# Two routed expert stages rebuilt: choices in the dense stage, answers scattered by choice, a wide shared expert, and addressed weights as the stationary side of the GLU up product

**Profile.** How to read it: one execution, slowest core, us unless ns; L and a number is a source line. 1 busy time by engine, 2 the same in 40 slices (tenths; PEclk the granted TensorE clock), 3 DMA queues, 4 the chain that set the end, 5 groups by cost and what they waited for, 6 DMA issues and landing times.

```text
span 1261.0 us, 20194 instructions
## 1 busy us (share of the span) xinstructions
PE 1043.7 (83%) x6385; PEld 654.6 (52%) x6386; DVE 600.2 (48%) x1130; ACT 410.1 (33%) x610; POOL 444.8 (35%) x485
## 2 busy tenths in 40 slices
PE   0698499899999999973766667548999999999996
PEld 0554256466666666641333233225677776767774
DVE  8846477754454455456334442247365333323231
ACT  0221466533333333330323331113265333333331
POOL 9400033333333333301456666411111244444432
PEclk9955699999999999985989999868899999999998
DMA  8300031135444444326763323241251122222221
GB/s 283 112 0 1 19 114 61 58 95 158 141 126 152 143 137 142 119 89 259 207 168 65 76 49 54 40 144 35 75 188 38 38 37 37 42 33 42 34 37 22
DMA packets 67833, 115.70 MB, mean 92 GB/s; under 512 B 9203, under 2 KB 40232, under 8 KB 67523
## 3 DMA queue, kind: packets, MB, share of 16 engines
q1 hardware_dynamic: 51747, 86.14, 22.6%
q0 software_dynamic: 15744, 22.56, 10.5%
q10 hardware_dynamic: 288, 6.29, 1.2%
HBM read 95.81 MB, written 19.14 MB: 91 GB/s over the span
## 4 chain that ended last, share of the span: by engine, by line
PE 61%; issue 11%; DMA 9%; DVE 8%; POOL 8%; ACT 2%; POOLq 1%; SPq 0%; DVEq 0%; ACTq 0%
PE ps L1487 13%; PE ps L1489 13%; PE ps L1488 13%; DMA residual_rows<-ybuf,idx_out 7%; PE ps L1482 5%; PE ps L1665 3%; PE ps L1667 3%; PE ps L1666 3%; POOL h L609 2%; POOL residual_rows L635 2%; PE ps L1721 2%; POOL xcur L618 2%; PE ps L1550 1%; DVE R L982 1%; PE ps L1581 1%
## 5 line engine op out<-in xcount | busy, mean ns | idle before, releaser
L609 POOL TENSOR_TENSOR h<-h,R 128x512 f32<-128x512 f32 x96 | 127.5, 1328 | 366.6 <-ACT h L785 257.3
L1487 PE MATMUL ps<-R 128*128 128x512 f16 (+1 forms) x448 | 156.9, 362 | 15.3 <-DVE R L1135 8.8
L1488 PE MATMUL ps<-R 128*128 128x512 f16 (+1 forms) x448 | 156.8, 361 | 0.0
L1489 PE MATMUL ps<-R 128*128 128x512 f16 (+1 forms) x448 | 156.7, 361 | 0.0
L862 ACT ACTIVATE h<-ps,unscale 128x1024 f32<-128x1024 f32 x55 | 61.4, 1117 | 233.9 <-PE ps L1489 233.9
L1159 DVE TENSOR_TENSOR h<-ps,h 128x512 f32<-128x512 f32 x96 | 66.1, 689 | 146.7 <-POOL h L609 146.7
L618 POOL DMA_INDIRECT xcur<-normed_rows,idx_in x94 | 94.7, 1007 | 100.3 <-POOL idx_in L614 71.5
L791 ACT ACTIVATE hT<-h 128x512 f16<-128x512 f32 x96 | 60.5, 630 | 195.6 <-DVE h L1159 186.0
L1487 PE MATMUL ps<-R,hT 128*128 (+1 forms) x440 | 119.9, 273 | 0.0
L1489 PE MATMUL ps<-R,hT 128*128 (+1 forms) x440 | 119.9, 272 | 0.0
L1488 PE MATMUL ps<-R,hT 128*128 (+1 forms) x440 | 119.8, 272 | 0.0
(11 more groups left out here) (264 smaller groups left out, 2034.6 us busy)
## 6 DMA issues: line engine op xcount, KB each, us to landing
R<-weights_by_expert SPq DMA_DIRECT2D x192, 128.0 KB, 3.0
spare<-in_w SPq DMA_DIRECT2D x48, 384.0 KB, 3.9
R<-in_w SPq DMA_DIRECT2D x30, 512.0 KB, 4.1
R<-in_wgu SPq DMA_DIRECT2D x32, 192.0 KB, 6.2
normed_rows<-R SPq DMA_DIRECT2D x8, 512.0 KB, 3.9
R<-in_w ACTq DMA_DIRECT2D x1, 4096.0 KB, 13.6
R<-in_wd SPq DMA_DIRECT2D x8, 384.0 KB, 6.3
spare<-in_w SPq DMA_DIRECT2D x6, 512.0 KB, 4.8
```

The costliest lines, as they stand in the source:

```text
L609: pool.tensor_tensor(s_gate[:, b], s_gate[:, b], combs[:, n % RING], ALU.mult).then_inc(m_comb, 1)
L1487: nc.tensor.matmul(out, a_hi, w_hi, start=start, stop=False)
L1488: nc.tensor.matmul(out, a_hi, w_lo, start=False, stop=False)
L1489: return nc.tensor.matmul(out, a_lo, w_hi, start=False, stop=stop)
```

**Timings so far.**

| | before |
|---|---|
| median of the runs | 1259.92 us |
| profiled execution, its span | 1262.74 us, 1261.0 us |
| PE busy | 1043.7 us (83%) |
| DVE / ACT / POOL busy | 600.2 / 410.1 / 444.8 us |
| chain that ended last: PE, issue, DMA, DVE, POOL | 61%, 11%, 9%, 8%, 8% |
| instructions | 20194 |

**Task.**

```python
# block 2: 16 experts of 192 units, computed for all tokens, weighted by the top 8
g = einsum('th,ehi->tei', x, w_gate); u = einsum('th,ehi->tei', x, w_up)
out = einsum('tei,eih->th', silu(g) * u * combine[:, :, None], w_down)
# block 3, on the normed rows: the best 2 of 8 experts of 256 units
logits = x @ gate_w.T; probs = softmax(logits); rw, sel = top_k(probs, 2); rw = rw / sum(rw)
for e in range(8):
    h = gelu(x @ w1[e].T) * (x @ w3[e].T)
    out = out + combine[:, e:e + 1] * (h @ w2[e].T)
# block 4, on rows normed again: a shared expert of 1024 units for all, and the best 2 of 8 like it
hs = gelu(x @ Ws1.T + bs1); acc = hs @ Ws2.T + bs2
h = gelu(einsum('btd,efd->btef', x, W1) + b1)
y = einsum('btef,edf->bted', h, W2) + b2
acc = (acc + einsum('bted,bte->btd', y, gates)) / sqrt(1 + 2 / 8)
```

**Change tried.** Six things change together. The second block's steps also carry, for the lots that are done, the norm (its reciprocal root by vector operations), fp16 rows, their transposes, the logits with weights in three bf16 parts, and the choice of two; in the same steps all weights of block 3 are scanned for their peak and split in two fp16 parts. The GLU stage reads fp16 rows fetched six tiles ahead and writes its answers to a row for each choice in HBM, with no add; block 4 sums them with X, which stays on the chip. In its up product each weight block is stationary, at an address from a register, and 128 tokens move; units come out transposed, so there is no transpose between the products. The shared expert runs in 4 lots of 512 tokens and 8 steps. Block 4's routing runs inside it. Its routed tiles keep their form, on rows fetched as fp16.

```diff
-                pool.wait_ge(t_y[i], t + 1)
-                if not (isinstance(u, int) and u == 0):
-                    pool.wait_ge(added[i], 16 * u)
...
-                pool.indirect_dma_start(out=res_d if i == 0 else out_d, out_offset=bass.IndirectOffsetOnAxis(ap=idx_out[:, b:b + 1], axis=0),
-                                        in_=ybuf[:, b, :], in_offset=None, compute_op=ALU.add).then_inc(added[i], 16)
...
+            for t in range(6):
+                fetch(0, t)
+            pool.wait_ge(dest_ok, 1)
+            for t in range(SLOT_TILES):
+                pool.wait_ge(g_y, t + 1)
+                pool.indirect_dma_start(out=y_d, out_offset=bass.IndirectOffsetOnAxis(ap=dest[:, t:t + 1], axis=0),
+                                        in_=glu_y[:, t % Y_RING], in_offset=None).then_inc(scattered[t % Y_RING], 16)
+                if t + 6 < SLOT_TILES:
+                    fetch(0, t + 6)
...
-                    if i == 0:
-                        w = pick_e(w13, e)
-                        for k in range(KC):
-                            ins = nc.tensor.matmul(ps[:, 2 * b, :], xT[:, k, :], w[:, k, :], start=(k == 0), stop=(k == KC - 1))
...
+            def glu_up(t):
+                pe.wait_ge(g_xT, t + 1)
+                if t >= 2:
+                    pe.wait_ge(g_h, t - 1)
+                w = at(w13, expert(t))
+                for j in range(4):
+                    out, units = ps[:, t % 2, j * P:(j + 1) * P], slice(j * P, (j + 1) * P)
+                    for k in range(KC):
+                        x_hi, x_lo = (x16T[:, t % 2, v, k, :] for v in range(2))
+                        nc.tensor.matmul(out, w[:, 0, k, units], x_hi, start=(j == 0 and k == 0), stop=False, skip_group_check=True)
+                        nc.tensor.matmul(out, w[:, 0, k, units], x_lo, start=False, stop=False, skip_group_check=True)
+                        ins = nc.tensor.matmul(out, w[:, 1, k, units], x_hi, start=False, stop=(k == KC - 1), skip_group_check=True)
+                ins.then_inc(g_up, 1)
+
+            def glu_down(t):
+                pe.wait_ge(g_low, t + 1)
+                if t >= 2:
+                    pe.wait_ge(g_y, t - 1)
+                w = at(w2c_blocks, pe.value_load(tmap_c[0:1, t:t + 1], min_val=0, max_val=w2c_high + E1 // 2 - 1))
+                for j in range(KC):
+                    ins = parts(ps[:, 6 + t % 2, 0:C], glu_hT[:, t % 2, 0, j, :], glu_hT[:, t % 2, 1, j, :], w[:, 0, j, :], w[:, 1, j, :], j == 0, j == KC - 1)
+                ins.then_inc(g_down, 1)
...
+            for t in range(SLOT_TILES):
+                glu_up(t)
+                if t + 2 < SLOT_TILES:
+                    glu_T(t + 2)
+                if t >= 2:
+                    glu_down(t - 2)
...
+            for t in range(SLOT_TILES):
+                gelu_glu(t)
+                if t >= 1:
+                    glu_units_hi(t - 1)
+                if t + 2 < SLOT_TILES:
+                    glu_rows(t + 2)
+                if t >= 2 and t % 3 != 2 and early < EARLY:
+                    early_hi(early)
+                    early += 1
...
+            for m in range(SHARED_STEPS):
+                shared_gate(m)
+                t = row_tile(m - 2)
+                if t is not None:
+                    shared_T(t)
+                t = row_tile(m - 3)
+                if t is not None:
+                    logits2(t)
+                if m == 23:
+                    rank(1)
+                if m == 28:
+                    learn_slots(1)
+                if m >= 2:
+                    shared_down(m - 2)
```

More of the change, by code:

```diff
@@ L369, in by_loop @@
[L369 to L375, removed]
+        dest_ok = sem("dest_ok")
+        r_done = [sem(f"r_done{i}") for i in range(2)]
+        g_in = [[sem(f"g_in{i}{b}") for b in range(4)] for i in range(2)]
+        g_T = sem("g_T"); g_xT = sem("g_xT"); g_up = sem("g_up"); g_act = sem("g_act"); g_h = sem("g_h"); g_hT = sem("g_hT")
+        g_high = sem("g_high"); g_low = sem("g_low"); g_down = sem("g_down"); g_y = sem("g_y")
@@ new lines, in token_mixers, with row_tile @@
+        scattered = [sem(f"scattered{b}") for b in range(Y_RING)]
+        added = sem("added")
+        y_in = [sem(f"y_in{g}") for g in range(LOTS)]
+        x3_ok = sem("x3_ok")
+        s_gate_ok = sem("s_gate_ok"); s_h = sem("s_h"); s_high = sem("s_high"); s_low = sem("s_low"); s_dn = sem("s_dn"); x4_ok = sem("x4_ok")
+        out_stored = sem("out_stored")
+        def row_tile(m):
+            for g, first in ((1, 1), (2, 7), (3, 14)):
+                if first <= m < first + LOT:
+                    return g * LOT + m - first
+            return None
@@ new lines, in out_store @@
+            def out_store(g):
+                sp.wait_ge(x4_ok, 2 * (g + 1))
+                sp.dma_start(out_d[g * WIDE:(g + 1) * WIDE].rearrange("(t p) c -> p t c", p=P), X[:, g * LOT:(g + 1) * LOT, :]).then_inc(out_stored, 16)
+            for t in range(LOT):
+                rows_store(1, t)
+            for m in range(SHARED_STEPS):
+                t = row_tile(m - 1)
+                if t is not None:
+                    rows_store(1, t)
+                if m == 9:
+                    sp.wait_ge(x3_ok, 2 * LOTS)
+                for q in late_pieces(m + 2):
+                    if q < STAGED_LATE:
+                        late_load(q)
+                if m == 26:
+                    sp.wait_ge(learnt_ok[1], 1)
+                    late_load(STAGED_LATE)
+                    late_load(STAGED_LATE + 1)
+                if m % HCD == 3 and m > HCD:
+                    out_store(m // HCD - 1)
@@ L532, in _ @@
+            for q in range(STAGED_LATE + 2, LATE):
+                late_load(q)
+            out_store(LOTS - 1)
+            sp.wait_ge(added, 16 * SLOT_TILES)
+            sp.wait_ge(spare_rows, 32)
         @block.gpsimd
@@ new lines, in _ @@
+            for stored in rows_stored[1]:
+                pool.wait_ge(stored, 16 * TILES // len(rows_stored[1]))
+            pool.wait_ge(tokens_ok[1], 1)
+            for t in range(4):
+                fetch(1, t)
+            pool.wait_ge(out_stored, 16 * LOTS)
+            for t in range(SLOT_TILES):
+                pool.wait_ge(g_y, SLOT_TILES + t + 1)
+                if t:
+                    pool.wait_ge(added, 16 * t)
+                pool.indirect_dma_start(out=out_d, out_offset=bass.IndirectOffsetOnAxis(ap=token[:, t:t + 1], axis=0),
+                                        in_=ybuf[:, t % 2, :], in_offset=None, compute_op=ALU.add).then_inc(added, 16)
+                if t + 4 < SLOT_TILES:
+                    fetch(1, t + 4)
@@ new lines, in _ @@
+            act.wait_ge(r_done[0], 1)
+            for t in range(2):
+                glu_rows(t)
+            early = 0
+            for t in range(SLOT_TILES):
[7 more added lines that the diff above has]
+                    early += 1
+            glu_units_hi(SLOT_TILES - 1)
@@ new lines, in _ @@
+            act.wait_ge(x3_ok, 2)
+            act.wait_ge(shared_bias_in, 16)
+            for t in range(LOT):
+                rows_hi(2, t)
+                if t:
+                    shared_home(t - 1)
+            shared_home(LOT - 1)
+            for m in range(SHARED_STEPS):
+                gelu_shared(m)
+                shared_hi(m)
+                t = row_tile(m - 1)
+                if t is not None:
+                    rows_hi(2, t)
+                t = row_tile(m - 2)
+                if t is not None:
+                    shared_home(t)
+                if m == 22:
+                    act.wait_ge(top_d[1], 1)
+                    nc.scalar.activation(ex1[:], ex1[:], ACT.Exp, scale=1 / TOKEN_SCALE).then_inc(top_e[1], 1)
+                for q in late_pieces(m):
+                    late_hi(q)
@@ L926, in _ @@
+            for t in range(SLOT_TILES):
+                gelu_wide(t)
+                if t:
+                    wide_hi(t - 1)
+            wide_hi(SLOT_TILES - 1)
         @block.vector
@@ new lines, in find_slots @@
+                link(nc.vector.tensor_tensor(place, rank, upto.rearrange("p e t -> p t e"), ALU.add))
+                for k in range(TOP1):
+                    last = nc.vector.tensor_tensor(pk[:, k], hot_all[:, k], place, ALU.mult)
+                link(last)
+                link(nc.vector.tensor_reduce(slot_f, pk[:], AX.X, ALU.add))
+                link(nc.vector.tensor_copy(slot[:], slot_f))
+                nc.vector.tensor_scalar(slot_p[:, 0], slot[:], P - 1, None, ALU.bitwise_and)
+                link(nc.vector.tensor_scalar(slot_p[:, 1], slot[:], P.bit_length() - 1, None, ALU.logical_shift_right))
@@ new lines, in _ @@
+            nc.vector.tensor_tensor(den[:], top[:, :, 1], top[:, :, 0], ALU.subtract).then_inc(top_d[0], 1)
+            find_slots(0)
+            learnings(0)
+            dve.wait_ge(top_e[0], 1)
+            link(nc.vector.tensor_scalar(mx[:], den[:], 1.0, None, ALU.add))
+            link(nc.vector.reciprocal(gate[:, 0, :], mx[:]))
```

(263 more changed lines are left out.)

1384 lines of the change are left out of this document (624 added, 760 removed).

**Estimate beforehand.** The prediction took matmul work to bound the dense stage and adds into residual rows, each waiting for the last, the GLU stage. Its terms, +20 - 14 - 53 - 5 - 25 = -77, gave 1183 us, range 1135 to 1230.

**After the run.** Slower: a run takes 9.5% more time than it did.

The kernel takes 1379.54 us, the median of 4 runs (1377.31 to 1381.76), for 1259.86 us before: a ratio of 1.0946, 95% interval 1.0924 to 1.0967. It is 9.5% slower. The forecast was 1183 us.

A forecast was written before the change was run, and what follows sets the result against it.

The forecast's parts named there:

- keep: Routed tiles of block 4: the 39 tiles keep their 6.9 us each, 269 us, a change of 0.
- The shared expert: Shared expert stage: 32 wide steps of 2.6 us with routing in between, 107 us for 132, so -25 us.
- The dense stage: Gated dense stage: routing of three lots moves in, with 12 tiles of transposes and small matmuls and longer vector work, +20 us.
- The GLU stage: Routed GLU stage: no waits between scatters, rows fetched six ahead, about 4.4 us a tile, 172 us for 225, -53.
- The way to the other side: Slower case: addressed weight loads cost 0.22 us each, shared stage loses its 25 us; near 1310 us, chance of slower 0.06.
- The chance of 0.06: Whole kernel: the chance given to it becoming slower, against 0.93 for faster and 0.01 for within 0.2%.
- Routing gap: Dense stage's end to first GLU up product: only the last lot's routing remains, 39 us for 53, -14.
- passage: Last GLU add to first shared expert product: 27 us for 32, -5.

**Why the prediction was wrong.**

The kernel got slower by 9.5%, and the prediction had forecast 6% faster. It counted the matmul engine's work, and left out the order in which the other engines' queues take theirs.

- **Main cause: the fetch of rows stands behind an answer's add on GpSimd's queue in the last stage.** The prediction said that the 39 routed tiles keep their 6.9 us each, since their matmuls don't change. They took 404.4 us for 289.3. In GpSimd's loop the fetch of tile t+4 comes after the add of tile t, which waits for that tile's answers; the rows then landed after the matmul engine had reached them, and it waited 88.6 us in 35 places. With the fetch put ahead of that wait and nothing else, the kernel took 1260.88 us for 1379.54, and the stage 283.6 us. A ring of four buffers was no lead of four tiles: the buffer of the fifth tile was free at 998.4 us, and the fetch into it started at 1036.62 us, behind that tile's add. The kernel before had its fetch ahead of the wait for answers, and its matmul engine never waited for fetched rows in this stage. The step that failed is "keep": the matmuls kept their form, but the order of fetch and add was turned round. The diff has the same order in the GLU stage's loop, and the last stage's was not followed.
- **The waits also cost clock.** The granted clock was 0.94 with them and 0.99 without. After 12 of the 35 waits the first matmuls ran at the lower level (eight transposes in 1.92 us for 1.04), and such a tile took some 11.2 us for 9.7, an estimated 18 us in all. So the reordering gave 120.8 us in the stage, more than the waits; some 14 us of it stay open. The Trainium skill, "TensorE: Matmul & The Clock Gate", section "HAM oscillation — how this bites in real kernels", says that a matmul loop which stalls for transfers between its tiles starts every one of them at the low clock. The trace agrees in part, with 12 of 35.
- **The shared expert: -25 us forecast, +39.6 measured.** Two things failed. What it cost before was taken as 132 us and is 117.6, read from the first product of its first tile (854.05 us) to that of the first routed tile (971.7). And the time after was taken as matmul work with routing in between, 107 us; it is 157.2, of which the engine is busy for 114.5 us at a granted clock of 0.87. The largest part was again order: each step's cut of the next lot's rows stood behind the cut of its units on ScalarE and VectorE, which waits for the matmul engine. With the rows first the wait for them fell from 24.0 to 1.2 us, the stage's gelus spanned 119.1 us for 146.6, and the kernel took 1355.28 us. Waits of 16 us for the routing and the units stay. Even with both orders mended the rebuild saves little engine work here: it is busy for 107.9 of 128 us, for 115.1 of 118 us before.
- **The dense stage: +20 forecast, +34.5 measured.** The direction was right and the term too small. From 178 us to its end the matmul engine is busy for 376.6 us for 361.9 (+15), at a granted clock of 0.98 for 1.00, and idle for 25 us for 5 (+20). 11.1 us of that are waits of the row transposes for the low part of rows on VectorE, 6.3 us waits for the gated units. The sum counted the added matmuls and too little for side work on a queue that the main chain passes. No run took this side work apart, so its split stays a reading of the trace.
- **The GLU stage came out right, in part by luck**: -52.1 us for -53, 4.3 to 4.4 us a tile. The end of the waits between adds was read rightly. But a matmul whose stationary side has a register address was taken as 0.11 us and is about 0.085, so the 24 of a tile took some 2.1 us for 2.6, and the rest of the tile 2.2 us for the 1.8 that were left to it; two errors cancel. The rows are also not fetched six tiles ahead, since they have four buffers. With a constant address a matmul takes 0.056 us. With that address (always the first expert's weights) and fetches ahead of their wait, first to last up product took 126.0 us for 166.5. With a constant address alone it took 164.8: 33.3 us of waits for late rows and a granted clock of 0.86 for 0.97 took the place of slow loads. Fetches put first with the register address kept were not run. The Trainium skill, "TensorE: Matmul & The Clock Gate", section "Wait — 56ns, not 53.3ns?", has 56 ns from one matmul of 128 columns to the next at the high clock; the run with the constant address agrees, at 0.056 us.
- **The way to the other side** was foreseen with a wrong mechanism: it put 0.22 us on each weight load and took the shared stage's 25 us as lost, near 1310 us. The loads never cost that. The shared stage did stall, and by more than was said. The chance of 0.06 was far too low for a rebuild that gives several queues a new order.
- **Routing gap and passage** came out at -11.5 and -9.3 us for -14 and -5.

So the rebuild itself saves time. With both orders mended and all its work kept the kernel took 1232.08 us, 0.9756 of before (0.9725 to 0.9787). Against the forecast of 1183 us that leaves 49 us. Some 36 of them are the shared expert, which takes 128 us (816.3 to 944.6) for 117.6 before where 25 less were forecast, and some 15 the dense stage.

**What to carry to other kernels.**

Where an engine serves two streams, prefetches and results, look at what stands in front of each prefetch in its queue: the ring's depth is worth nothing if the prefetch is issued behind a wait for a late result. When a rewrite is said to keep a stage, compare the order of each queue as well as the matmuls. Ask the same of each side task slipped into a pipelined step, and put what a faster engine needs next ahead of what waits for it. And when one limit is taken away with no gain, look for the wait that has taken its place before calling the limit free.

**What the runs showed of the hardware.**

- A stationary operand at a register address cost about 0.03 us more per matmul of 128 columns (0.25 us for three against 0.056 us for each; 24 took some 2.1 us for 1.35). The trace has register operations of 46 ns on the sequencer at the line of the first of the three:

```profile
L1919 PEldq FUSED_REGOPS  x312: 46/46/66, 619.8 to 786.3; - x156
```

- An indirect transfer of 128 rows that only writes took 0.99 us on GpSimd, and its adding form 1.59 us in the last stage and 2.12 us on average in the GLU stage before, with VectorE and ScalarE splitting weights beside it. What made it longer there was not tried.
